# A decoder layer on eight cores: paired slots with side-by-side projections, 128-row operands, a shift matrix built on chip, gate and value later, 13 first fillers

**Profile.** How to read it: one execution, slowest core, us unless ns; L and a number is a source line. 1 busy time by engine, 2 the same in 40 slices (tenths; PEclk the granted TensorE clock), 3 DMA queues, 4 the chain that set the end, 5 groups by cost and what they waited for, 6 DMA issues and landing times.

```text
span 74.4 us, 1293 instructions; the slowest of 8 cores (69.4 to 74.4 us)
## 1 busy us (share of the span) xinstructions
PE 66.8 (90%) x384; PEld 50.6 (68%) x384; DVE 47.5 (64%) x178; ACT 35.3 (47%) x105; POOL 27.6 (37%) x56
## 2 busy tenths in 40 slices
PE   4951999999999999999999689869999999999960
PEld 2311866326556967959765289449999999999940
DVE  0056850243615996882997974845999999576970
ACT  6000368806242677165346778012964294856300
POOL 4650300000004765872699985581000003347000
PEclk9999555555555559999999999999999999999999
DMA  0997999999920000000000000000000000000002
GB/s 4 213 175 261 279 316 286 335 347 327 352 117 0 0 0 4 0 9 9 0 0 0 0 0 0 0 0 9 0 0 0 0 0 4 9 0 0 0 0 71
DMA packets 2231, 5.81 MB, mean 78 GB/s; under 512 B 272, under 2 KB 912, under 8 KB 2224
## 3 DMA queue, kind: packets, MB, share of 16 engines
q1 hardware_dynamic: 2192, 5.73, 25.5%
q0 software_dynamic: 32, 0.00, 0.0%
HBM read 5.60 MB, written 0.13 MB: 77 GB/s over the span
## 4 chain that ended last, share of the span: by engine, by line
PE 77%; DVE 9%; DMA 6%; POOL 2%; issue 1%; SPq 1%; DVEq 0%
PE ps L1144 11%; PE ps L978 8%; PE ps L942 7%; DMA xnat<-in_x 6%; PE ps L1134 5%; PE ps L1133 5%; PE ps L1132 5%; PE ps L1102 3%; PE ps L1084 3%; PE ps L930 2%; DVE nmax L693 2%; DVE xn L541 2%; PE ps L931 2%; PE ps L960 2%; PE ps L958 2%; POOL rstd L325 2%
## 5 line engine op out<-in xcount | busy, mean ns | idle before, releaser
L355 POOL TENSOR_TENSOR wl<-wffn,wh 128x256 fp32r<-128x256 f32 x15 | 10.5, 728 | 1.2 <-ACT wh L428 1.2
L1144 PE MATMUL ps<-wffn,aa 128*128 128x128 f32 x72 | 10.5, 276 | 0.0
L1132 PE MATMUL ps<-xfh,wh 128*128 128x256 f32 x30 | 9.6, 319 | 0.0
L1144 PEld LDWEIGHTS ps<-wffn,aa 128*128 128x128 f32 x72 | 9.3, 192 | 0.2 <-DVE aa L855 0.2
L504 ACT ACTIVATE sg<-ps 128x256 f32<-128x256 f32 x16 | 5.9, 384 | 7.1 <-PE ps L1134 7.0
L1134 PE MATMUL ps<-xfh,wl 128*128 128x256 f32 x30 | 8.5, 285 | 0.0
L1133 PE MATMUL ps<-xfl,wh 128*128 128x256 f32 x30 | 8.5, 282 | 0.0
L855 DVE TENSOR_TENSOR aa<-sg,ps 128x256 f32<-128x256 f32 (+1 forms) x17 | 6.7, 399 | 1.4 <-PE ps L1144 0.7
L341 POOL TENSOR_TENSOR tot<-tot 128x128 f32<-128x128 f32 (+5 forms) x6 | 1.8, 296 | 14.5 <-DVE kq L606 14.5
L908 PE MATMUL ps<-junk 128*128 128x512 bf16 x19 | 6.2, 478 | 0.9 <-DVE junk L544 0.9
L871 DVE SCALAR_TENSOR_TENSOR xtok<-ps,r_tw,xtok 128x128 f32<-128x128 f32 x20 | 6.0, 344 | 0.8 <-PE ps L1144 0.8
(11 more groups left out here) (191 smaller groups left out, 134.1 us busy)
## 6 DMA issues: line engine op xcount, KB each, us to landing
wffn<-in_wffn SPq DMA_DIRECT2D x6, 576.0 KB, 11.7
proj<-in_proj SPq DMA_DIRECT2D x1, 497.0 KB, 6.6
post<-in_post SPq DMA_DIRECT2D x1, 416.0 KB, 7.5
early<-in_early SPq DMA_DIRECT2D x1, 279.0 KB, 4.6
ctxT<-in_ctxT SPq DMA_DIRECT2D x1, 256.0 KB, 7.9
xmix<-in_x_mix SPq DMA_DIRECT2D x1, 192.0 KB, 2.8
ints<-in_ints SPq DMA_DIRECT2D x1, 162.0 KB, 6.8
xnat<-in_x SPq DMA_DIRECT2D x1, 128.0 KB, 4.6
```

Of the source, the lines that this page charges most:

```text
L355: g.tensor_tensor(wl[:, e - WHOLE], wffn[:, e, 0:2 * C], wh[:, e - WHOLE].bitcast(F32), ALU.subtract).then_inc(wl_done, 1)
L1132: t.matmul(dst, hi, xfh[:], start=True, stop=False)
L1144: last = t.matmul(y_at(e, h), aa[:, e % DEPTH, tile(h)], wffn[:, e, 2 * C:3 * C], start=e <= E, stop=e != E)
```

**Old kernel.**

| | us |
|---|---|
| time, median of 3 runs | 76.58 (75.91 to 76.83) |
| span of the profiled execution, slowest core (core 7) | 74.4 |
| span of the other cores | 69.4 (core 6) to 74.2 |
| PE busy, core 7 | 66.8 |
| DVE, ACT, POOL busy, core 7 | 47.5, 35.3, 27.6 |

**Computes.**

```python
x_last = concatenate([zeros_like(x[:, :1]), x[:, :-1]], axis=1)
b_a = x_last - x                                   # x is the layer-normed input
xx = x + b_a * miu_x
h = tanh(xx @ A).reshape(5, B * T, 32)             # a flat reshape of (B*T, 160)
miu = einsum('smk,skc->smc', h, Bp).reshape(5, B, T, C) + lam
x5 = x[None] + b_a[None] * miu
w_in, k_in, v_in, r_in, g_in = x5
w = td_miu + tanh(w_in @ tdA) @ tdB
k = k_in @ Wk.T * exp(minimum(w, 0.0))
v = v_in @ Wv.T
r = r_in @ Wr.T
g = tanh(g_in @ Wg1) @ Wg2
y = wkv6(r, k, v, w, u)                            # the recurrence over T = 256
```

**Modification.**

- The slots are ordered w, r, k, g, v and treated in pairs (w, r), (k, g), (v). A projection writes slot 0 of a pair to partitions 0 to 31 and slot 1 to 32 to 63, in five matmuls of 52 columns to a slot, so that one strided tanh serves a pair.
- `bp`, `hT` and `w1` have 128 rows, with zeros where nothing is used; `tdA` is taken 128 columns wide.
- The identity and the shift matrix are made by GpSimd and VectorE and no longer transferred (each core's `early` transfer drops from 279 KB to about 81 KB); `turn` has 128 rows and is issued by ScalarE.
- The projection of slot v and the matmuls of g and v come later, and Wg1 is applied to `xT` and to `mixed` in two accumulating matmuls in place of one on their sum.
- The fillers ahead of the first transpose are 4 and 9 in place of 10.

```diff
-ORDER = (0, 3, 1, 2, 4)
-W_, R_, K_, V_, G_ = range(NS)
+ORDER = (0, 3, 1, 4, 2)
+W_, R_, K_, G_, V_ = range(NS)
-EARLY, NEARLY = _offsets((("ident", P), ("shift", NS * SRC), ("A", NS * LR), ("cols", 10)))
+EARLY, NEARLY = _offsets((("A", NS * LR), ("cols", 10)))
+PAIR = 2
+HR = PAIR * LR
...
-        bp = sb("bp", [LR, NS, C])
+        bp = sb("bp", [P, NS, C])
+        tdA = proj[:, PROJ["tdA"][0]:PROJ["tdA"][0] + P]
-        hT = sb("hT", [LR, NS, SRC * NS])
+        hT = sb("hT", [P, MT, SRC * NS])
-        w1 = sb("w1", [TDR, S])
+        w1 = sb("w1", [P, S])
...
 (GpSimd)
-            pool.dma_start(turn[:], turn_d).then_inc(d_turn, 16)
+            g.memset(ident[:], 1.0).then_inc(eye_done, 1)
+            pool.wait_ge(eye_done, 1)
+            g.affine_select(ident[:], ident[:], [[-1, P]], ALU.is_equal, 0.0, base=0, channel_multiplier=1).then_inc(eye_done, 1)
...
 (ScalarE)
+            act.dma_start(turn[:], turn_d).then_inc(d_turn, 16)
-                for i in range(NS):
-                    src = bank[HB[q]][i * LR:(i + 1) * LR, 0:n] if i < P // LR else bank[HB[q]][0:LR, S:S + n]
-                    last = a.activation(hT[:, s0:s1, :].rearrange("m s (t i) -> m (s t) i", i=NS)[:, :, i], src, ACT.Tanh)
-                last.then_inc(h_done, 1)
-            tanh_of(0)
-            tanh_of(1)
-            tanh_of(2)
+            def coefficients_tanh(k):
+                n = LR * len(SLOTS[k])
+                act.wait_ge(h_pe, k + 1)
+                a.activation(hT[0:n, k, :].rearrange("m (t i) -> m t i", i=NS),
+                             bank[HB[k]][0:n, 0:NS * SRC].rearrange("m (i t) -> m t i", i=NS), ACT.Tanh).then_inc(h_done, 1)
+            coefficients_tanh(0)
+            coefficients_tanh(1)
...
+            coefficients_tanh(2)          # behind the copy kq0
...
 (VectorE, ahead of the first statistics)
+            v.memset(bp[HR:P], 0.0).then_inc(pad_done, 1)
+            v.memset(hT[HR:P], 0.0).then_inc(pad_done, 1)
+            v.memset(hT[LR:HR, MT - 1], 0.0).then_inc(pad_done, 1)
+            dve.wait_ge(d_turn, 16)
+            dve.wait_ge(eye_done, 2)
+            for k in range(MT):
+                n = len(SLOTS[k])
+                eye = lambda o: ident[:, o:o + n * ROWS].rearrange("p (s q) -> p s q", s=n)[:, :, 0:SRC]
+                v.scalar_tensor_tensor(shift[:, SLOTS[k][0] * SRC:(SLOTS[k][-1] + 1) * SRC].rearrange("p (s q) -> p s q", s=n),
+                                       eye(0), turn[:, 1 + k:2 + k].bitcast(F32), eye(1), ALU.mult, ALU.subtract).then_inc(shift_done, 1)
...
 (TensorE)
-            warm(10, 7)
+            warm(4, 7)
             pe.wait_ge(d_turn, 16)
             turn0 = pe.value_load(turn[0:1, 0:1], min_val=0, max_val=NS - 1)
             turns = [(turn0 + s * (B * S % NS)) % NS for s in ORDER]
-            pe.wait_ge(d_early, 16)
+            warm(9, 7)
+            pe.wait_ge(eye_done, 2)
...
-                t.matmul(b[:, 0:n], A[:, 0:P], xx[:, s0 * SRC:s1 * SRC], start=True, stop=True)
-                t.matmul(b[0:LR, S:S + n], A[:, P:GR], xx[:, s0 * SRC:s1 * SRC], start=True, stop=True).then_inc(h_pe, 1)
+                for i in range(NS):
+                    for o, p in enumerate(SLOTS[k]):
+                        last = t.matmul(bank[HB[k]][o * LR:(o + 1) * LR, i * SRC:(i + 1) * SRC], A[:, i * LR:(i + 1) * LR],
+                                        xx[:, p * SRC:(p + 1) * SRC], start=True, stop=True)
+                last.then_inc(h_pe, 1)
...
-                t.matmul(MIU[p], bp[:, p, :], hT[:, p, bass.ds(turns[p], S)], start=True, stop=True).then_inc(miu_pe, 1)
+                t.matmul(MIU[p], bp[:, p, :], hT[:, k, bass.ds(turns[p], S)], start=True, stop=True).then_inc(miu_pe, 1)
...
-            t.matmul(bank[3][0:TDR, 0:S], W["tdA"], mixed[:, W_], start=False, stop=True).then_inc(w1_pe, 1)
+            t.matmul(bank[2][:, 0:S], tdA, mixed[:, W_], start=False, stop=True).then_inc(w1_pe, 1)
             miu(K_)
-            pe.wait_ge(h_done, 3)
-            miu(G_)
...
             t.matmul(bank[6][:, 0:S], W["WkT"], x5[:, K_], start=True, stop=True).then_inc(k_pe, 1)
-            miu(V_)
+            miu(G_)
+            coefficients(2)
...
             level(0)
             level(1)
+            miu(V_)
-            t.matmul(bank[7][:, 0:S], W["Wg1"][:, 0:P], x5[:, G_], start=True, stop=True)
+            t.matmul(bank[7][:, 0:S], W["Wg1"][:, 0:P], xT[:, 1:], start=True, stop=False)
+            t.matmul(bank[7][:, 0:S], W["Wg1"][:, 0:P], mixed[:, G_], start=False, stop=True)
             level(2)
-            t.matmul(bank[7][0:LR, S:2 * S], W["Wg1"][:, P:GR], x5[:, G_], start=True, stop=True).then_inc(g1_pe, 1)
+            t.matmul(bank[7][0:LR, S:2 * S], W["Wg1"][:, P:GR], xT[:, 1:], start=True, stop=False)
+            t.matmul(bank[7][0:LR, S:2 * S], W["Wg1"][:, P:GR], mixed[:, G_], start=False, stop=True).then_inc(g1_pe, 1)
             level(3)
```

More of the change, by code:

```diff
@@ L50 @@
 SLOTS = [(0, 1), (2, 3), (4,)]
-PROJECTED = [(0, 1), (1, 3), (3, NS)]
 LN_MIX, LN_OWN, LN_X, LN_F = 0, MT, MT + NK, MT + 2 * NK
@@ L108, in decoder_layer @@
         EA = {n: early[:, o:o + w] for n, (o, w) in EARLY.items()}
-        ident, shift, A = EA["ident"], EA["shift"], EA["A"]
+        A = EA["A"]
+        ident = sb("ident", [P, P])
+        shift = sb("shift", [P, NS * SRC])
         col = {n: EA["cols"][:, i:i + 1] for n, i in COL.items()}
-        turn = sb("turn", [1, NS], I32)
+        turn = sb("turn", [P, MT + 1], I32)
         xnat = sb("xnat", [P, NK, C])
-        bp = sb("bp", [LR, NS, C])
+        bp = sb("bp", [P, NS, C])
         proj = sb("proj", [P, NPROJ])
@@ L212, in decoder_layer @@
         ln_rstd = sem("ln_rstd")
-        mix_pe, mixT_done, xx_done = sem("mix_pe"), sem("mixT_done"), sem("xx_done")
+        mixT_pe, mixT_done = sem("mixT_pe"), sem("mixT_done")
+        mix_pe, xx_done = sem("mix_pe"), sem("xx_done")
+        eye_done, shift_done, pad_done = sem("eye_done"), sem("shift_done"), sem("pad_done")
         own_pe, own_done, dx_done = sem("own_pe"), sem("own_done"), sem("dx_done")
@@ L243, in decoder_layer @@
         block = stack.enter_context(nc.Block())
-        MIU = [bank[b][:, 0:S] for b in (0, 1, 7, 5, 0)]
-        MIXED = (W_, R_, K_, G_, V_)
-        HB = (7, 4, 2)
+        HB = (3, 4, 5)
+        MIU = [bank[b][:, 0:S] for b in (0, 1, 3, 7, 5)]
         Y = (4, 5)
@@ L298, in _ @@
             sp.dma_start(xnat[:], x_v).then_inc(d_x, 16)
-            sp.dma_start(bp[:], bp_d).then_inc(d_bp, 16)
+            sp.dma_start(bp[0:HR], bp_d).then_inc(d_bp, 16)
             sp.dma_start(proj[:], proj_d).then_inc(d_proj, 16)
@@ L380, in _ @@
             a = nc.scalar
+            act.dma_start(turn[:], turn_d).then_inc(d_turn, 16)
             act.preload_act_table(ACT.Exp)
             for k in range(MT):
-                act.wait_ge(mix_pe, k + 1)
+                act.wait_ge(mixT_pe, k + 1)
                 n = len(SLOTS[k]) * ROWS
                 a.activation(xmT[:, k, 0:n], bank[k][:, 0:n], ACT.Copy).then_inc(mixT_done, 1)
[L388 to L391, removed]
-                for i in range(NS):
-                    src = bank[HB[q]][i * LR:(i + 1) * LR, 0:n] if i < P // LR else bank[HB[q]][0:LR, S:S + n]
-                    last = a.activation(hT[:, s0:s1, :].rearrange("m s (t i) -> m (s t) i", i=NS)[:, :, i], src, ACT.Tanh)
-                last.then_inc(h_done, 1)
-            tanh_of(0)
-            tanh_of(1)
-            tanh_of(2)
-            act.wait_ge(w1_pe, 1)
-            a.activation(w1[:], bank[3][0:TDR, 0:S], ACT.Tanh).then_inc(w1_done, 1)
+            def coefficients_tanh(k):
[5 more added lines that the diff above has]
+            coefficients_tanh(1)
+            act.wait_ge(w1_pe, 1)
+            a.activation(w1[:], bank[2][:, 0:S], ACT.Tanh).then_inc(w1_done, 1)
+            act.wait_ge(w2_pe, 1)
+            a.activation(dec[:], bank[2][:, S:2 * S], ACT.Exp, bias=col["td_miu"]).then_inc(dec_done, 1)
+            act.wait_ge(r_pe, 1)
+            act.wait_ge(init_p, 4)
+            for n in range(NH):
+                a.activation(rp[head(n), :, n, :], bank[4][head(n), 0:S].rearrange("p (k t) -> p k t", k=NK), ACT.Copy).then_inc(r_done, 1)
+            act.wait_ge(k_done, 1)
+            a.activation(kq0[:], kq[:], ACT.Copy).then_inc(kq0_done, 1)
+            coefficients_tanh(2)
             act.wait_ge(d_post, 16)
@@ L408, in _ @@
             a.activation(wqc[:], W["wq"], ACT.Identity, bias=wq_mean[:, 1:2]).then_inc(wq_step, 1)
-            act.wait_ge(w2_pe, 1)
-            a.activation(dec[:], bank[3][:, S:2 * S], ACT.Exp, bias=col["td_miu"]).then_inc(dec_done, 1)
-            act.wait_ge(r_pe, 1)
-            act.wait_ge(init_p, 4)
-            for n in range(NH):
-                a.activation(rp[head(n), :, n, :], bank[4][head(n), 0:S].rearrange("p (k t) -> p k t", k=NK), ACT.Copy).then_inc(r_done, 1)
-            act.wait_ge(k_done, 1)
```

(102 more changed lines are left out.)

**After the run.** The edit saved 9.0% of the run time.

The changed kernel takes 69.66 us (69.60 to 69.72, four runs) against 76.70 beside it: a ratio of 0.910 (95% interval 0.904 to 0.916), 7.0 us less. The span of the slowest core goes from 74.4 to 67.9 us, and the eight cores lie within 66.6 to 67.9. Ratios and their intervals leave out runs in which the cores of one die were slower together, or that were over 1.5% above the fastest of their kernel.

A forecast was written before the change was run, and what follows sets the result against it. TensorE at 1.2 GHz was taken to bound the first 30 us. Savings of 3.9, 2.1, 1.0 and 0.5 against costs of 1.5 and 0.6 made minus 5.4, so 71.2 us; predicted 71.3, range 68.8 to 76.8.

The forecast's parts named there:

- The cause: First 30 us, TensorE at its lower clock, 1.2 GHz: the clock would rise early on all cores and mostly hold.
- The idea that both parts are needed: TensorE's clock: fillers reaching to 6.0 to 6.7 us raise it, 128 rows hold it; fillers alone 73 to 76 us.
- The early start: Before the first transpose: 198 KB less in the transfer ahead of xnat, an earlier start, 0.5 us saved.
- The narrow projections: On the path: 25 projections of 52 columns in place of six wide ones, plus 1.5 us as an estimate.
- From the first transpose to the matmul on w1: Core 7 needs 11.6 us, core 6, mostly fast, 7.7: 3.9 us saved, before the projections' plus 1.5.
- From there to the first level: From the matmul on w1 to the first level, 4.3 us at the low clock: about half goes, 2.1 us.
- The levels: The four levels behind the first level, partly VectorE's: 1.0 us saved.
- two more Wg1 products: Two more Wg1 matmuls at about 0.3 us each: plus 0.6 us.
- The contrary case: 32-column projections one behind another pull some core's clock down: 78.5 us; slower by over 2% had chance 0.19.

**Why the prediction held, and where its sum was off.**

The forecast was 71.3 us with a range of 68.8 to 76.8; the kernel took 69.66 us against 76.70. Direction and cause were right, and the gain was 1.6 us larger than forecast. Several steps missed, in both directions: on core 7 the stretch up to the matmul on w1 gained 3.25 us more than forecast, and the start came out 1.65 us worse. That these partly cancel, in a range of 8 us, is luck.

**The cause.** The main cause of the gain is TensorE's granted clock between about 10 and 28 us, which was 1.2 GHz before and is 2.4 GHz after (core 7: the matmul pair on w1 took 1.22 us and takes 0.70). Two small edits to the old kernel show that this is enough. With 17 fillers instead of 10 and with the operands `bp`, `hT`, `w1` and `tdA` padded to 128, and nothing else changed, it took 68.7 us against 76.0. That is all of the gain, with none of the new projections, tanh, shift matrix or order, and no core's mean clock was below 0.994. Each alone on the old kernel: 17 fillers 72.6 us (against 76.0), padding 71.7 us (against 76.6). With the fillers alone, the cores that kept the clock had spans of 66.2 to 67.2 us and those that lost it 69.2 to 70.5, in one execution; with the padding too, all had 66.0 to 66.8, so beyond the clock the padding is worth about 0.4 us of these spans at most. The two are substitutes in part: the fillers raise the clock early, and the padding brings it back sooner where it is lost (with padding alone it was back at 14.6 to 18.0 us on the seven cores that had lost it, against 24.4 to 29.0 before), and keeps it. The Trainium skill, "TensorE: Matmul & The Clock Gate", section "What's actually happening", says that the throttled state is the default and that activity releases it. The traces agree for the fillers: in the old kernel with both edits, core 7 ran 17 of them at the slow pace of 0.43 us each until about 6.8 us, and the first transpose behind them was fast (0.27 us). Being busy was not enough, though: in the old kernel core 7 was busy without a break from 13 to 24 us, at 1.2 GHz, with 32-row and 64-column operands in the stream.

**The idea that both parts are needed** was too strong. In the changed kernel, thin operands put back alone gave 70.9 us, and five fillers fewer gave 70.1. Neither lost the gain. So it isn't shown which part of the change keeps its clock up: no run took out both at once, and the new projections or the new order may help too.

**The early start, minus 0.5 us, was wrong in sign.** I took the 13 fillers as one run ending at 6.0 to 6.7 us. They are 4, then a wait for the transfer of `turn` and for register arithmetic, then 9. On core 7 TensorE idled from 2.9 to 4.5 us, the fillers ended at 8.5, and the first transpose came 1.15 us later than before. The clock, too, rose only at 10.2 us there, and by 8.1 us on four other cores. Nor did the smaller transfer bring the first operand earlier: the write of the normed rows for the first transpose started at 6.3 to 7.3 us over the eight cores, against 5.3 to 7.1 before. Put ahead of the wait in one piece, the fillers made seven cores about 1 us faster and left one without the clock for a while (68.0 us), so that the time stayed at 69.9.

**The narrow projections, forecast as plus 1.5 us since 25 of them replace six wide ones on the path, cost nothing.** The 10 matmuls of 52 columns for a pair of slots (20 instructions) took 0.65 us, and the 5 for the single slot (10 instructions) took 0.65 us as well: the second slot of a pair, which writes to other partitions, added no time, so the two overlap. All 25 take 1.9 us. The six wide ones had needed about 3.1 us at the low clock and 2.0 at the high one, from start to start.

**From the first transpose to the matmul on w1** I forecast 3.9 less 1.5, so 2.4 us saved; it was 5.65. The old structure with fillers and padding needs 7.2 us for the stretch, which saves 4.4; the rest of the change brings it to 6.0, even with its first 1.9 us at the low clock. In it one tanh of 0.38 us stands for five strided ones of 1.3 us; how much of the 1.2 us is the tanh's wasn't tested by itself.

**From there to the first level** (the levels are the matmul pairs that solve the recurrence) I forecast 2.1 saved, and 1.67 was. **The levels**, minus 1.0 for the clock and plus 0.6 for two more Wg1 products at 0.3 each, together minus 0.4, came out at minus 0.3. But the levels take 9.1 us in the old order at the high clock and 10.0 in the new one, with g's and v's matmuls moved between them: a Wg1 product takes about 0.45 us from start to start, not 0.3, so the two cost about 0.9 us. On core 7 the changed kernel is 1.1 us behind the old one with the two small edits when the levels are done: 0.8 us from the later start and 0.9 in the levels, less 0.6 gained between. Their times differ by 1.0 us in the same direction, 69.7 and 68.7, but they were measured in different sessions and their ratios overlap.

**The contrary case**, in which the narrow matmuls pull the clock down, didn't occur: no run of the change shows a core below a mean of 0.995. Its 78.5 us doesn't follow from its terms either: 76.6 and 3 and 1.7 make 81.3, and what the shortened slow stretch gives back was not sized.

**What to carry to other kernels.**

Compare the duration of the same matmul shape early and late in a trace: here a pair took 1.22 us early and 0.70 late with TensorE fully busy, that was the clock, and it was worth more than all restructuring. Then try the two cheap edits by themselves, fillers up to the first real matmul and zero rows in thin operands, before anything is restructured. Judge them by the slowest of all cores and over several runs, since a clock that is lost on one core in eight sets the time of the whole.

**What the runs showed of the hardware.**

- The recorded clock can be 1.00 over a slow stretch. In the change it reads 1.00 from 7 to 10 us on core 7, where a 104-column pair took 0.59 us, as at 1.2 GHz, and not the 0.36 of the high clock.
- A busy TensorE lost its clock: in the old kernel with 17 fillers it fell at about 12.7 us on core 1, with 0.32 us of idle time in a run of 32-row and 64-column matmuls. Two more cores lost it, and five kept it in the same order. With 128 rows in the same order no core's mean was below 0.994 in any of four runs.
- With the 13 fillers in one piece, cores that idled 0.2 to 1.5 us behind them kept the clock (core 0: 0.72 us, transposes of 0.30 and 0.33 us), and core 5, which idled 1.89 us, lost it for 3 to 4 us. In other runs of that kernel other cores were hit.
- Padding a matmul from 32 to 128 rows costs TensorE no time: at the high clock its pair takes 0.59 to 0.69 us with 128 rows and 0.69 with 32. In the old order the next one starts 0.43 to 0.53 us behind it, not 0.62 as where the number of rows changes.
- Side-by-side narrow matmuls overlap: ten instructions of 52 columns for one slot took 0.65 us, and twenty for two slots, which write to partitions 0 to 31 and 32 to 63, took 0.65 us too.
